# Inverse softmax row sums spread through DRAM by DMA in place of selection matmuls, and five up-projections moved ahead of the last output projection

**Profiler page.** How to read it: one execution, slowest core, us unless ns; L and a number is a source line. 1 busy time by engine, 2 the same in 40 slices (tenths; PEclk the granted TensorE clock), 3 DMA queues, 4 the chain that set the end, 5 groups by cost and what they waited for, 6 DMA issues and landing times.

```text
span 2507.1 us, 35794 instructions
## 1 busy us (share of the span) xinstructions
PE 2349.9 (94%) x13182; PEld 1389.6 (55%) x13182; DVE 1650.0 (66%) x2803; ACT 1265.3 (50%) x1787; POOL 1832.5 (73%) x1350
## 2 busy tenths in 40 slices
PE   7799999999999999999999999999987899999998
PEld 5444544545454544545454545445444777877776
DVE  3666666665757566666657575666685677887775
ACT  1344444444444444444444444444444677777776
POOL 2476777777787777777776877677676577887887
PEclk7899999999999999999999999999999899999999
DMA  1000000000000000000000000000100000000000
GB/s 58 5 1 9 7 8 13 1 13 1 13 1 14 1 14 13 1 13 1 13 1 13 1 13 1 14 9 1 46 27 17 13 26 26 26 13 26 26 22 22
DMA packets 59417, 34.18 MB, mean 14 GB/s; under 512 B 4022, under 2 KB 58340, under 8 KB 58988
## 3 DMA queue, kind: packets, MB, share of 16 engines
q1 hardware_dynamic: 57452, 30.55, 4.3%
q10 hardware_dynamic: 1792, 1.36, 0.2%
HBM read 23.51 MB, written 8.39 MB: 13 GB/s over the span
## 4 chain that ended last, share of the span: by engine, by line
PE 65%; DVE 15%; POOL 7%; issue 7%; ACT 5%; DMA 0%; DVEq 0%; POOLq 0%; SPq 0%; ACTq 0%
PE ps_out L1287 11%; DVE neg_max L892 8%; PE ps_pair L1269 5%; PE ps_pair L1246 4%; ACT probs L665 4%; PE ps_pair L1275 3%; PE ps_pair L1271 3%; PE ps_pair L1273 3%; POOL probs_sum L572 3%; PE ps_pair L1368 3%; PE ps_pair L1370 3%; PE ps_pair L1369 3%; PE ps_prep L1230 2%; PE ps_prep L1223 2%; PE ps_sum L1299 2%
## 5 line engine op out<-in xcount | busy, mean ns | idle before, releaser
L892 DVE TENSOR_REDUCE neg_max<-ps_pair 128x2 f32<-128x1024 f32 x512 | 601.7, 1219 | 174.8 <-PE ps_pair L1246 174.8
L665 ACT ACTIVATE probs<-ps_pair 128x1024 f32<-128x1024 f32 x512 | 502.3, 1028 | 215.4 <-PE ps_pair L1275 213.3
L590 POOL TENSOR_TENSOR gated_lo<-gated,gated_hi 128x512 fp32r<-128x512 f32 x320 | 417.0, 1323 | 113.3 <-ACT gated_hi L720 106.7
L1287 PE MATMUL ps_out<-probs,v_sb 128*64 128x512 f32 x2048 | 497.3, 606 | 0.0
L572 POOL TENSOR_TENSOR probs_sum<-probs_sum,probs 128x1024 f32<-128x1024 f32 x128 | 304.5, 2379 | 214.3 <-ACT probs L665 214.3
L568 POOL TENSOR_TENSOR probs_sum<-probs 128x1024 f32<-128x1024 f32 x128 | 304.3, 2377 | 199.9 <-ACT probs L665 197.8
L575 POOL TENSOR_TENSOR probs_sum<-probs_sum,probs 128x1024 f32<-128x1024 f32 x128 | 302.9, 2367 | 18.9 <-POOL probs_sum L572 0.9
L862 DVE TENSOR_TENSOR rope_c<-ps_prep,cos_sb 128x256 f32<-128x256 f32 (+1 forms) x180 | 108.5, 603 | 255.5 <-PE ps_prep L1225 255.2
L675 ACT ACTIVATE o_t<-ps_out 128x512 f32<-128x512 f32 x128 | 76.5, 598 | 343.4 <-PE ps_out L1287 343.4
L1287 PEld LDWEIGHTS ps_out<-probs,v_sb 128*64 128x64 f32 x2048 | 124.5, 136 | 223.9 <-issue 223.9
L1269 PE MATMUL ps_pair<-q_block,k_pair 64*128 64x512 f32 x1024 | 231.3, 447 | 8.3 <-DVE neg_max L892 8.3
(11 more groups left out here) (197 smaller groups left out, 4414.5 us busy)
## 6 DMA issues: line engine op xcount, KB each, us to landing
x_in<-in_L_attn_x_dram SPq DMA_DIRECT2D x16, 256.0 KB, 3.2
x_again<-in_L_attn_x_dram SPq DMA_DIRECT2D x16, 256.0 KB, 3.5
x_after_attention<-y_t SPq DMA_DIRECT2D x16, 256.0 KB, 2.4
x_in<-x_after_attention SPq DMA_DIRECT2D x16, 256.0 KB, 3.1
xe_again<-x_after_attention SPq DMA_DIRECT2D x16, 256.0 KB, 3.4
out_dram<-out_sb SPq DMA_DIRECT2D x16, 256.0 KB, 2.4
sel_raw<-const_sel_dram SPq DMA_DIRECT2D x1, 1024.0 KB, 7.5
spread_raw<-const_spread_dram SPq DMA_DIRECT2D x1, 1024.0 KB, 7.5
```

Source lines behind the costliest of these rows:

```text
L590: nc.gpsimd.tensor_tensor(gated_lo[:, g % SPLITS, :], gated[:, g % GATED, :], gated_hi[:, g % SPLITS, :].bitcast(F32), ALU.subtract).then_ ...
L665: nc.scalar.activation(probs[:, s % 4, :, :], ps_pair[s % 2][:], ACT.Exp).then_inc(exp_done, 1)
L892: nc.vector.reduce_max(neg_max[:, group % 2, qt, pair % GP:P:HD], ps_pair[i][:], AX_X, negate=True).then_inc(max_done, 1)
L1287: last = mm(ps_out[HD * j:HD * j + HD, :], v_sb[b % 2][:, kt, kv * HD:(kv + 1) * HD], probs[:, s % 4, j, :], start=(kt == 0), stop=(kt == ...
```

**Timings so far.**

| | us |
|---|---|
| median of 3 runs | 2511.21 (2509.0 to 2512.02) |
| profiled execution | 2509.17, span 2507.1 |
| TensorE busy / VectorE / ScalarE / GpSimd | 2349.9 / 1650.0 / 1265.3 / 1832.5 |
| granted clock of TensorE, mean | 0.982 |
| scaling of one pair, L908 | 0.687 |
| store of 256 KB (y_t) / load of 256 KB (x_again), issue to landing | 2.4 / 3.1 |
| tail: last row sums start | 1902.52 |
| tail: last projection done, first up-projection starts | 1922.04 |
| tail: first down-projection (L1379) starts | 1931.37 |

**Task.**

```python
x = x + layernorm(attention(layernorm(x)))   # 16 query heads, 4 key/value heads of 64, LoRA, RoPE
#   attn = softmax(q k^T / 8);  out = attn v;  then the output projection Wo
x = x + layernorm(ffn(layernorm(x)))         # 64 routed experts (top 8) and 2 shared ones
```

**Modification.** The inverse of the row sums is stored to DRAM by four DMAs per batch (8 rows of 256 floats each). Eight loads per batch, one per pair, read it back with each of two rows of 512 floats repeated over 64 partitions, into a ring of four tiles in SBUF. VectorE multiplies `o_t` by that tile, one pair per period in periods 4 to 11 of the slot (before: two per period in periods 2 to 6). The selection matmuls, the constant `sel`, and the split of the inverse go. `ps_post` is held by the projection alone. After the last batch the first five up-projections, with their activations and weighings, stand ahead of the projections; the turn of y stands after the seventh, not between the second and third.

```diff
+        def store_inverse(a):
+            sp.wait_ge(inv_done, a + 1)
+            for k in range(4):
+                sp.dma_start(inverse_dram[a, :, k, :], inv_sum[32 * k:32 * k + PAIRS, :]).then_inc(inv_stored, 16)
+        def load_inverse(a, pair):
+            n = a * PAIRS + pair
+            if pair == 0:
+                sp.wait_ge(inv_stored, 4 * 16 * (a + 1))
+            if n >= INV_RING:
+                sp.wait_ge(scaled, n - INV_RING + 1)
+            source = inverse_dram[a, pair].rearrange("(j h) s -> j (h s)", j=2).unsqueeze(1).to_broadcast([2, HD, S])
+            sp.dma_start(inv_wide[:, n % INV_RING, :], source).then_inc(inv_loaded[pair], 16)
...
+            if not first:
+                inverses(b.const - 1)
...
+        for c in range(EARLY):
+            activate(Batch(0), c)
         for pair in range(PAIRS):
             out_hi(NB - 1, pair)
...
-            dve.wait_ge(spread_done, n + 1)
+            dve.wait_ge(inv_loaded[pair], 16 * (a + 1))
             dve.wait_ge(o_copied, n + 1)
-            nc.vector.tensor_tensor(o_t[:, n % O_RING, :], o_t[:, n % O_RING, :], spread_bank(pair, alone), ALU.mult).then_inc(scaled, 1)
+            nc.vector.tensor_tensor(o_t[:, n % O_RING, :], o_t[:, n % O_RING, :], inv_wide[:, n % INV_RING, :], ALU.mult).then_inc(scaled, 1)
...
-                if b > 0 and spread_at(r, 1) is not None:
-                    scale_out(b - 1, spread_at(r, 1))
...
+                if b > 0 and SCALE <= r < SCALE + PAIRS:
+                    scale_out(b - 1, r - SCALE)
...
-        dve.wait_ge(const_loaded, 6 * 16)
-        nc.vector.tensor_copy(sel_max[:], sel_max_raw[:])
-        nc.vector.tensor_copy(sel[:], sel_raw[:]).then_inc(set_dve, 1)
+        dve.wait_ge(const_loaded, 4 * 16)
+        nc.vector.tensor_copy(sel_max[:], sel_max_raw[:]).then_inc(set_dve, 1)
...
-                if b > 0 and spread_at(r, 1) is not None:
-                    spread_inverse(b - 1, spread_at(r, 1))
...
-        for pair in range(PAIRS + 3):
-            if pair >= 3:
-                project(a, pair - 3, alone=True)
-            if pair < PAIRS:
-                spread_inverse(a, pair, alone=True)
         pe.wait_ge(set_dve2, SET_DVE)
-        for k in range(LEAD):
-            if k == 2:
-                turn_y(a)
-            up(Batch(0), k)
+        pe.wait_ge(inv_done, NB)
+        for c in range(EARLY):
+            up(Batch(0), c)
+        for pair in range(PAIRS):
+            project(a, pair)
+        for c in range(EARLY, LEAD):
+            up(Batch(0), c)
+        turn_y(a)
```

More of the change, by code:

```diff
@@ L42, in has, with layer_program @@
         return self.const * per_batch + k > 0
-def layer_program(nc, ctx, args, x1_dram, out):
+def layer_program(nc, ctx, args, x1_dram, inverse_dram, out):
     (x, Wq, Wk, Wv, Wo, qA, qB, kA, kB, vA, vB, oA, oB, router_w, router_b,
-     w1, b1, w2, b2, sw1, sb1, sw2, sb2, cos_t, sin_t, ident_d, sel_d, sel_m_d, one_hot_d, low_rows_d, spread_d) = args
+     w1, b1, w2, b2, sw1, sb1, sw2, sb2, cos_t, sin_t, ident_d, sel_m_d, one_hot_d, spread_d) = args
     NB, S, D = x.shape
@@ L63, in layer_program @@
     ROUND_LAG = 2
+    EARLY = 5
     HIDDEN, GATED, SPLITS = 3, 5, 8
@@ L114, in layer_program @@
     ident = sb("ident", [P, P])
-    sel = sb("sel", [P, PAIRS, 2, P], F32R)
     sel_max = sb("sel_max", [P, GP, P], F32R)
     one_hot = sb("one_hot", [P, PAIRS, 32])
-    low_rows = sb("low_rows", [P, 1])
     neg_max = sb("neg_max", [P, 2, TT, P])
@@ L121, in layer_program @@
     inv_sum = sb("inv_sum", [P, S // 2])
-    inv_hi = sb("inv_hi", [P, S // 2], F32R)
-    inv_split = sb("inv_split", [P, S // 2], F32R)
+    INV_RING = 4
+    inv_wide = sb("inv_wide", [P, INV_RING, S])
     y_t = sb("y_t", [P, S])
@@ L202, in layer_program @@
         ("wo_raw", [P, PAIRS * P], F32))
-    w_fold, sel_raw, sel_max_raw = over(
+    w_fold, sel_max_raw = over(
         at_k0 + 16384,
         ("w_fold", [P, 3, 512], F32),
-        ("sel_raw", [P, PAIRS, 2, P], F32),
         ("sel_max_raw", [P, GP, P], F32))
@@ L260, in layer_program @@
     stacked = sem("stacked")
-    spread_done = sem("spread_done")
+    inv_stored = sem("inv_stored")
+    inv_loaded = [sem(f"inv_loaded{pair}") for pair in range(PAIRS)]
     y_turned = sem("y_turned")
     inv_done = sem("inv_done")
-    inv_hi_done = sem("inv_hi_done")
-    inv_lo_done = sem("inv_lo_done")
     scaled = sem("scaled")
@@ L366, in layer_program @@
     X_STATS, X_NORM = 13, 14
-    INV_HI = 1
-    SPREAD = 2
+    INVERSE = 1
+    SCALE = 4
     O_SPLIT = 5
@@ L371, in layer_program @@
     Y_COPY, Y_NORMED = 14, 15
[L373 to L379, removed]
     def lora_of(o):
@@ L441, in _ @@
         sp.dma_start(sin_sb[:], sin_t).then_inc(const_loaded, 16)
-        sp.dma_start(sel_raw[:], sel_d).then_inc(const_loaded, 16)
         sp.dma_start(sel_max_raw[:], sel_m_d).then_inc(const_loaded, 16)
         sp.dma_start(one_hot[:], one_hot_d).then_inc(const_loaded, 16)
-        sp.dma_start(low_rows[:], low_rows_d).then_inc(const_loaded, 16)
         sp.dma_start(router_sb[:], router_w).then_inc(loaded_small, 16)
@@ L467, in load_x_again, with inverses @@
             sp.dma_start(x_again[:], x_tiles[:, bass.ds(a.index() * TT, TT), :]).then_inc(x_again_loaded, 16)
+        def store_inverse(a):
[10 more added lines that the diff above has]
+            sp.dma_start(inv_wide[:, n % INV_RING, :], source).then_inc(inv_loaded[pair], 16)
+        def inverses(a):
+            store_inverse(a)
+            for pair in range(PAIRS):
+                load_inverse(a, pair)
         def load_x1(c):
@@ L505, in slot @@
                 load_spread()
+            if not first:
+                inverses(b.const - 1)
+            if not left:
                 load_first_x1()
@@ L520, in _ @@
             slot(Batch(b), left=NB - 1 - b, first=b == 0)
+        inverses(NB - 1)
         load_x_again(Batch(NB - 1))
@@ L675, in copy_out @@
             nc.scalar.activation(o_t[:, n % O_RING, :], ps_out[:], ACT.Copy).then_inc(o_copied, 1)
-        def inverse_hi(a):
-            act.wait_ge(inv_done, a + 1)
-            nc.scalar.activation(inv_hi[:], inv_sum[:], ACT.Copy).then_inc(inv_hi_done, 1)
         def out_hi(a, pair):
@@ L750, in slot @@
                     exponentials(Batch(0))
-                if b > 0 and r == INV_HI:
-                    inverse_hi(b - 1)
                 if b > 0 and O_SPLIT <= r < O_SPLIT + PAIRS:
@@ L808, in _ @@
             slot(b)
-        inverse_hi(NB - 1)
         copy_out(NB * PAIRS - 1)
+        act.wait_ge(set_act2, 1)
+        act.wait_ge(set_dve2, 1)
+        for c in range(EARLY):
+            activate(Batch(0), c)
         for pair in range(PAIRS):
@@ L813, in _ @@
         copy_y(NB - 1)
-        act.wait_ge(set_act2, 1)
-        act.wait_ge(set_dve2, 1)
         for c in range(LEAD):
-            activate(Batch(0), c)
+            if c >= EARLY:
+                activate(Batch(0), c)
             if c >= ROUND_LAG:
@@ L895, in inverse, with scale_out @@
             dve.wait_ge(sums_done, (a + 1) * PAIRS)
+            if a > 0:
+                dve.wait_ge(inv_stored, 4 * 16 * a)
             nc.vector.reciprocal(inv_sum[:], ps_sum[:, 0:S // 2]).then_inc(inv_done, 1)
[L898 to L904, removed]
+        def scale_out(a, pair):
             n = a * PAIRS + pair
-            dve.wait_ge(spread_done, n + 1)
+            dve.wait_ge(inv_loaded[pair], 16 * (a + 1))
             dve.wait_ge(o_copied, n + 1)
-            nc.vector.tensor_tensor(o_t[:, n % O_RING, :], o_t[:, n % O_RING, :], spread_bank(pair, alone), ALU.mult).then_inc(scaled, 1)
+            nc.vector.tensor_tensor(o_t[:, n % O_RING, :], o_t[:, n % O_RING, :], inv_wide[:, n % INV_RING, :], ALU.mult).then_inc(scaled, 1)
         def y_stats(a):
@@ L1073, in slot @@
                 t = b * PERIODS + r
-                if b > 0 and spread_at(r - 1, 4) is not None:
-                    scale_out(b - 1, spread_at(r - 1, 4))
                 kind, c, n = job_at(t - 1, 3)
@@ L1097, in slot @@
                     inverse(b - 1)
-                if b > 0 and r == INV_HI:
-                    inverse_lo(b - 1)
+                if b > 0 and SCALE <= r < SCALE + PAIRS:
+                    scale_out(b - 1, r - SCALE)
                 if r == X_STATS and b + 2 < NB:
@@ L1159, in _ @@
         inverse(NB - 1)
-        inverse_lo(NB - 1)
+        for c in range(EARLY):
+            weigh_hidden(Batch(0), c)
         for pair in range(PAIRS):
-            scale_out(NB - 1, pair, alone=True)
+            scale_out(NB - 1, pair)
         y_stats(NB - 1)
-        for k in range(LEAD):
-            weigh_hidden(Batch(0), k)
-            if k == 2:
-                y_norm(NB - 1)
-                residual(NB - 1)
+        for c in range(EARLY, LEAD):
+            weigh_hidden(Batch(0), c)
+        y_norm(NB - 1)
+        residual(NB - 1)
         slots(experts_slot)
@@ L1301, in row_sums, with project @@
             last.then_inc(sums_done, 1)
```

(38 more changed lines are left out.)

**Predicted.** The prediction took TensorE to set the pace in the attention stage. From 2511 us it took 41 us for the selection groups, 1 for the program's start and 3 at the tail: 2466; it predicted 2467 us, range 2455 to 2483.

**After the run.** New time over old: 1.0121, so slower.

The changed kernel takes 2540.95 us (median of 4 runs, 2539.73 to 2541.41) against 2510.17 us for the kernel before in the same comparison: a ratio of 1.0121, with a 95% interval of 1.0104 to 1.0139. It is slower by about 31 us, where 44 us of gain were forecast. The profiled execution has a span of 2538.8 us.

What follows compares the result with a forecast made beforehand.

Steps and rivals of the forecast that it cites:

- the DMA round trip: Inverses through DRAM: some 2.4 + 3.1 us by like transfers, against four periods of about 7 us in the slots.
- the pace of the splits: Tail: the row of scalings, splits and projections runs at 1.55 us per pair, to about 1925 instead of 1922 us.
- That part of the prediction: Slots: the round trip of 2.4 + 3.1 us fits in four periods of about 7 us before the first scaling.
- the counter-case that the prediction named: Slots: late inverses delay VectorE's maxima, 4 us per slot, 60 us, time 2526 us; slower by over 0.2%: chance 0.04.
- TensorE paces the slots: Attention stage: TensorE nearly always has work, so removing 120 selection groups at 0.38 us takes out 46 us, 41 net.
- less a tenth: Slots: about a tenth of the 46 us comes back as waits for VectorE and ScalarE, leaving 41 us net.
- The scaling, now from SBUF, stays off the path: Slots: VectorE's scaling, reading the inverse from SBUF, was to stay off the path; no cost was counted.
- The 3 us from the five early up-projections: Tail: five of seven up-projections, 0.93 us each, already done; first down-projection moves from 1931.4 to about 1928 us, 3 gained.
- the prediction's 1910.6 us: Tail: inverse ready at 1904.98 us; store and load put the first scaling at about 1910.6, five us later than before.

**Why the prediction was wrong.**

The forecast was 2467 us (its terms add up to 2466), 44 us faster; the kernel took 2540.95, 31 us slower.

**The main cause: each load of a pair's inverses took 5.13 us in place of about 3.** The prediction priced the DMA round trip, the store of the inverses to DRAM and the load back, by other transfers of 256 KB, which land in 2.4 and 3.1 us (the 3.1 is the load of x_in; the load of x_again takes 3.5), and took the scalings of the last batch to run at the pace of the splits, 1.55 us per pair. This is the step that failed most. The size was like, the shape was not: the load's source is two rows, each repeated 64 times, and it ran at 52 GB/s with 13.1% of the time of the 16 DMA engines, that of two. Eight such loads in a row, with nothing left to hide them in, put the end of the last projection at 1955.53 us, against 1922.04 before. With each load made as two DMAs over 64 partitions, the same bytes from the same rows ran at 167 GB/s, and the kernel took 2511.24 us: the shape of the loads alone is 29.7 us, nearly the whole of the loss. The Trainium skill, in "DMA: Bandwidth & Descriptors", section "Why a DMA increments its semaphore by 16 and not by 1", says that a copy is split over the largest number of engines, up to 16, that divides the slowest dimension of both sides that is not 1. By that rule a slowest dimension of 2 gives two engines and one of 64 gives 16; the traces agree: 13.1% is about what two engines can give, and 54.2% is more than eight can.

In the slots before the last the slow loads cost nothing: a slot takes 113.88 us with them and 113.91 with the wide ones, as four periods lie between the inverse and the first scaling. That part of the prediction held. Only in the last slot, where the loads stand in the queue behind 3.7 MB of expert weights and constants, did they hold up the scalings. VectorE waited there 3.7 us for one, then TensorE 5.0 us for a row maximum. This is the counter-case that the prediction named, late inverses that hold up VectorE and with it the maxima, in one slot instead of all. The loads of that slot begin at 1814.36 us, and between the row sums of its second and third pair lie 19.0 us where 14.3 were before. The slot takes 108.7 us to its last row sums, and 103.3 with the wide loads.

**The step that TensorE paces the slots, so that what leaves its stream leaves the time, was mis-sized.** Its waits were small, some 9 us in 230, and the prediction took that for proof; it counted 0.38 us for each of the 120 selection groups (two matmuls each, which spread the inverse of one pair of heads), 46 us, less a tenth. With 105 of them removed, all scalings of a batch then using the inverse of its first pair, the kernel took 2494.76 us against 2509.49: 0.14 us each. Part of the difference is the price: where a group stood behind the small matmuls of a turn, taking it out brought what follows closer by 0.23 us, not by the 0.41 between the group's start and the next instruction's, so 0.32 us in the mean over all places and 33.6 us in all. Of these, 11.5 turned into waits, for the exponentials (16.0 to 22.6 us) and for GpSimd's o_lo (9.8 to 14.7). The last row sums started 12.1 us sooner, and where the other 10 us went was not found. A group that stands in front of a place where TensorE must wait for another engine mostly fills that wait: at 17 places, with a wait for the exponentials right behind, what follows came only 0.08 us sooner.

**"The scaling, now from SBUF, stays off the path" was false.** The scaling is VectorE's, and VectorE has time; but in the changed kernel it took a median of 1.28 us in place of 0.69, and GpSimd's splits behind it took 1.46 us in the mean of the slots in place of 1.29. TensorE waits for these splits. With the selections cut to one per slot in both, scaling from a tile in SBUF in place of PSUM cost 11.5 us by the medians (6 by the two profiled executions). With all scalings in the slots cut to 8 columns the kernel with wide loads took 2494.18 us, 17.1 us less. Its slots took 113.05 us in place of 113.91, and 114.39 in the kernel before: the scaling took back 0.86 of the 1.34 us that a slot could have gained. The Trainium skill, in "SBUF — State Buffer", section "Who interferes with whom", says that a VectorE instruction with two inputs in SBUF contends with a GpSimd instruction that reads SBUF, and calls their shared ports an exclusive lock. The trace agrees that they contend: at a scaling that starts 0.74 us ahead of the end of GpSimd's sum, the operand in SBUF makes it last 1.28 us, and GpSimd's next instruction takes 1.19 in place of 0.75. It does not show a full stop: the scaling ends 0.54 us behind the sum, less than the 0.68 that it takes from PSUM.

**The 3 us from the five early up-projections did not come.** With wide loads, putting them back behind the projections gave 2511.97 us against 2511.24. The first down-projections need GpSimd's splits, which in the program come behind y's statistics; with the new order the first of them waited 3.13 us. And VectorE does the five early weighings ahead of the scalings: with wide loads the first scaling started 10.94 us behind the last row sums in the new order and 8.18 in the old. The store and the load were priced rightly there, as the prediction's 1910.6 us is 8.1 behind the last row sums; what it left out is that the weighings delay the scaling. With either order TensorE reached the next turn, of x_norm, some 48.5 us behind the last row sums, where it was 40.7 before. So even with wide loads what follows the last batch takes 8 us longer, where 3 were to be gained.

The terms add up. By the start of the last slot the changed kernel was 7.5 us ahead, all that is left of the removed groups. The last slot took it back, 7.6 us. From the last row sums to the first down-projection it is 56.2 us in place of 28.7, and to its first product with gated_lo, behind the wait of 3.1 us for GpSimd, 60.5 in place of 29.6: 30.9 us more, against 31 measured.

The one slot in which even wide loads do not pay is the last: from its start to its last row sums it takes 103.3 us with them and 101.1 before. With the scalings cut to 8 columns and the same loads in the queue it takes 99.1 us, so there too it is the scaling that costs, 4.2 us, and not the queue behind the weights.

**What to carry to other kernels.**

Price a DMA by its shape: two rows repeated 64 times are not a load of 128 rows, and the share of the engines' time in the profile shows at once how many carry it. Before counting the gain of removed matmuls on an engine that is 94% busy, look for what it waits on within one period in front of them and behind: here 33.6 us of matmuls taken out of the stream made the kernel 14.7 us faster, with waits of 0.3 to 1.2 us taking much of the rest. An operand moved from PSUM to SBUF frees a bank, but where VectorE then has both inputs in SBUF it meets GpSimd, and either can take longer: here the scaling went from 0.68 to 1.28 us. Work moved ahead into a wait also stands ahead in the order of the other engines: five weighings put before the scalings delayed these by 2.8 us.

**What was not expected of the hardware.**

A scaling of 8 of 512 columns from SBUF can last as long as one of all 512 from PSUM. In the kernel with wide loads and scalings of 8 columns in the slots, the shortest took 0.14 us, but their median is 0.75 us, against 0.69 for the full width from PSUM and 1.35 for the full width from SBUF. Over all 128 scalings, 8 of them of full width, the mean is 751 ns:

```profile
L911 DVE TENSOR_TENSOR o_t<-o_t,inv_wide 128x8 f32<-128x8 f32 (+1 forms) x128 | 95.9, 751 | 2.4 <-DMA inv_wide<-inverse_sums 2.4
```

And TensorE's clock was lower while it waited for the slow loads. These are the stretches from 1915 to 1935 us of the kernel before and of the changed one (us, busy us and instructions of PE, PEld, DVE, ACT and POOL, granted clock, DMA share, GB/s). TensorE was busy for 16.49 us at a granted clock of 1.00, that is 2.4 GHz, before; it was busy for 6.57 us at 0.50, that is 1.2 GHz, in the changed kernel:

```profile
1915.00:1935.00 20.00, 16.49 (x68) 11.86 (x69) 9.96 (x25) 12.08 (x19) 13.48 (x12) 1.00 0.05 14
...
1915.00:1935.00 20.00, 6.57 (x12) 3.34 (x12) 2.69 (x4) 2.52 (x4) 5.05 (x4) 0.50 0.13 52
```

A matmul of 512 columns there took 0.63 us in place of 0.39. This adds little, as the loads set the pace.
